# Self attention: one product per round, turns first, values and output in high and low parts; finer waits among the experts

## The edit

- `self_part`: round 0 has `turn_o(b-2)`, `copy_o` and `q(b+1)` ahead of the exponentials; round 1 `k(b+1)`; round 2 `v(b+1)`; round 3 `turn_x(b+2)`, `copy_x`, `evict_v(b+1)` and `wo(b-2)`. The turns move from the round's end to right behind the scores, and each round has one big product. Normed rows are made one round ahead, `add_x` and `store_x` come in round 0. For the last batch `wo` and `add_x` come in round 1.
- `v` and `wo` go through `three`: 12 products in fp32r in place of 4 in fp32. `low_xt` and `low_ot` are new: an ACT copy (high part) behind the exponentials and a POOL subtraction (low part) per batch for each of the two row operands. `Wv` and `Wo` are split once, before the first round, by ACT and DVE.
- Memory for it: low parts take the place of the raw operands (`raw_and_low`); `cx` has one buffer, `load_c` waits for the split of the one before, `norm_m` for the rotations of the one before (`p_r`); `zt` shares memory with later tiles (DVE's first `rotate` waits for the zero transfers), `OS` no longer shares with `qA` and its neighbours.
- Experts: PE waits ahead of each quarter of the gate and up products and ahead of the down products for just the pieces that these read. `UNITS` puts one single behind every sixth pair, the last behind the 96th; before, one about every seven, the last at the very end.

```diff
-UNITS = [u for p in range(NPAIR) for u in [p] + list(range(NPAIR + p * NONE // NPAIR, NPAIR + (p + 1) * NONE // NPAIR))]
+UNITS = [u for p in range(NPAIR) for u in [p] + ([NPAIR + p // 6] if p % 6 == 5 and p < 6 * NONE else [])]
...
         do("scores", m)
         do("tops", m)
         if u == 0:
+            do("turn_o", b - 2)
+            do("copy_o", b - 2)
+            do("q", b + 1)
+        if u == 1:
+            do("k", b + 1)
+            if b - 2 == NB - 1:
+                do("wo", b - 2)
+        if u == 2:
             do("load_x", b + 3)
-            do("evict_v", b)
-            do("copy_o", b - 2)
-            do("wo", b - 2)
-        if u == 1:
-            do("q", b + 1)
-        if u == 2:
-            do("k", b + 1)
+            do("v", b + 1)
         if u == 3:
-            do("v", b + 1)
+            do("turn_x", b + 2)
+            do("copy_x", b + 2)
+            do("evict_v", b + 1)
+            if b - 2 < NB - 1:
+                do("wo", b - 2)
         do("exps", m)
+        if u == 0:
+            do("low_ot", b - 2)
+        if u == 3:
+            do("low_xt", b + 2)
         do("weigh", m - 1)
         do("values", m - 2)
         do("turned", m - 1)
         do("copy_aw", m - 1)
         do("scaled", m - 2)
-        if u == 0:
-            do("turn_x", b + 1)
-            do("copy_x", b + 1)
+        for a, when in ((b - 3, 0), (b - 2, 1)):
+            if u == when and (when == 0 or a == NB - 1):
+                do("add_x", a)
+                do("store_x", a)
         if u == 1:
-            do("add_x", b - 2)
-            do("store_x", b - 2)
+            do("evict_q", b + 1)
             do("square", b - 1)
+            do("stats", b + 2)
         if u == 2:
-            do("evict_q", b + 1)
+            do("evict_k", b + 1)
             do("mean_square", b - 1)
             do("rms", b - 1)
-            do("stats", b + 2)
+            do("norm_x", b + 2)
         if u == 3:
-            do("evict_k", b + 1)
             do("norm_o", b - 1)
-            do("turn_o", b - 1)
-            do("norm_x", b + 2)
...
             def v(b):
                 pe.wait_ge(S["a_qA"], b + 1)
                 pe.wait_ge(S["v_qB"], b + 1)
+                pe.wait_ge(S["l_xl"], b + 1)
+                if b == 0:
+                    pe.wait_ge(S["v_ws"], 1)
                 for c in range(4):
-                    e = pe.matmul(bank(5), xT[:, c, :], WA[:, 2, c, :], start=(c == 0), stop=(c == 3))
+                    e = three(bank(5), lambda p: XTS[:, p, c, :], lambda p: WBL[:, 0, c, :] if p else WH[:, 0, c, :],
+                              c == 0, c == 3)
...
             def wo(b):
-                pe.wait_ge(S["a_oT"], b + 1)
-                pe.wait_ge(S["v_kT"], min(b + 3, NB))
+                pe.wait_ge(S["l_oo"], b + 1)
+                pe.wait_ge(S["v_kT"], min(b + 4, NB))
...
             def s2(n):
-                if n == 0 or ITEMS[n - 1][3] < k:
-                    pe.wait_ge(S["v_sp"], 6 * k + 6)
...
                 for w in range(2):
                     for c in range(4):
+                        if c % 2 == 0 and (n == 0 or ITEMS[n - 1][3] < k):
+                            pe.wait_ge(S["v_sp"], 6 * k + 2 * w + c // 2 + 1)
...
             def s4(n):
+                    if c != 1 and (n == 0 or ITEMS[n - 1][3] < k):
+                        pe.wait_ge(S["v_sp"], 6 * k + 5 + c // 2)
...
         def _(act):
+            def low_xt(b):
+                act.wait_ge(S["a_xT"], 2 * b + 1)
+                if b:
+                    act.wait_ge(S["p_v"], b)
+                act.activation(XTS[:, 0, :, :], xT[:, :, :], ACT.Copy).then_inc(S["a_xT"], 1)
...
+            for w in range(2):
+                act.activation(WH[:, w, :, :], WB[:, w, :, :], ACT.Copy).then_inc(S["a_ws"], 1)
             self_part(self_step, cross_step)
...
         def _(dve):
+            for w in range(2):
+                dve.wait_ge(S["a_ws"], w + 1)
+                dve.tensor_tensor(WBL[:, w, :, :], WB[:, w, :, :], WH[:, w, :, :].bitcast(f32),
+                                  ALU.subtract).then_inc(S["v_ws"], 1)
             self_part(self_step, cross_step)
...
         def _(pool):
+                if name == "low_xt" and 0 <= n < NB:
+                    pool.wait_ge(S["a_xT"], 2 * n + 2)
+                    pool.tensor_tensor(XTS[:, 1, :, :], xT[:, :, :], XTS[:, 0, :, :].bitcast(f32), ALU.subtract
+                                       ).then_inc(S["l_xl"], 1)
```

More of the change, by code:

```diff
@@ L328, in sb, with raw_and_low @@
             return stack.enter_context(nc.sbuf_tensor(name, shape, dt))
+        def raw_and_low(stack, name, shape):
+            with ExitStack() as own:
+                raw = sb(own, name, shape)
+            return raw, sb(stack, name + "L", shape, f32r)
         S = {n: top.enter_context(nc.semaphore("s_" + n)) for n in SIGNALS}
@@ L486, in bank0, with three @@
                 zero["free"] = (S[signal], count)
+            def three(out_, lh, rh, first, last):
+                pe.matmul(out_, lh(0), rh(0), start=first, stop=False)
+                pe.matmul(out_, lh(0), rh(1), start=False, stop=False)
+                return pe.matmul(out_, lh(1), rh(0), start=False, stop=last)
             def scores(m):
@@ L568, in wo @@
             def wo(b):
-                pe.wait_ge(S["a_oT"], b + 1)
-                pe.wait_ge(S["v_kT"], min(b + 3, NB))
+                pe.wait_ge(S["l_oo"], b + 1)
+                pe.wait_ge(S["v_kT"], min(b + 4, NB))
+                if b == NB - 1:
+                    pe.wait_ge(S["v_x1"], b)
+                if b == 0:
+                    pe.wait_ge(S["v_ws"], 2)
                 for c in range(4):
-                    e = pe.matmul(bank(6), oT[:, c, :], WA[:, 3, c, :], start=(c == 0), stop=(c == 3))
+                    e = three(bank(6), lambda p: oTL[:, c, :] if p else OTH[:, c, :], lambda p: WBL[:, 1, c, :] if p else WH[:, 1, c, :],
+                              c == 0, c == 3)
                 e.then_inc(S["p_wo"], 1)
@@ L633, in last @@
                 apply(2 * b + hh, 3)
[L635 to L639, removed]
             def rotate(b, kq, pm):
@@ L678, in join @@
                 for hh in range(2):
-                    e = three(bank(0), lambda p: WOS[:, p, hh, :], lambda p: OS[:, b % 2, p, hh, :], hh == 0, hh == 1)
+                    e = three(bank(0), lambda p: WOL[:, hh, :] if p else WOH[:, hh, :], lambda p: OS[:, b % 2, p, hh, :], hh == 0, hh == 1)
                 e.then_inc(S["p_wx"], 1)
@@ L802, in copy_x, with low_ot @@
                 if b:
+                    act.wait_ge(S["p_k"], b)
+                    act.wait_ge(S["l_xl"], b)
+                act.activation(xT[:, :, :], bank(0), ACT.Copy).then_inc(S["a_xT"], 1)
+            def low_xt(b):
+                act.wait_ge(S["a_xT"], 2 * b + 1)
+                if b:
                     act.wait_ge(S["p_v"], b)
-                act.activation(xT[:, :, :], bank(0), ACT.Copy).then_inc(S["a_xT"], 1)
+                act.activation(XTS[:, 0, :, :], xT[:, :, :], ACT.Copy).then_inc(S["a_xT"], 1)
+            def low_ot(b):
+                act.wait_ge(S["a_oT"], 2 * b + 1)
+                act.activation(OTH[:, :, :], oT[:, :, :], ACT.Copy).then_inc(S["a_oT"], 1)
             def evict_q(b):
@@ L847, in split_w @@
             def split_w():
[L848 to L849 removed]
+                for to, src in ((WXH, WX), (WVH, WV), (WOH, WO)):
+                    act.activation(to[:], src[:], ACT.Copy).then_inc(S["a_ws"], 1)
             def self_step(name, n):
@@ L854, in self_step @@
                         {"exps": exps, "copy_aw": copy_aw}[name](n)
-                elif name in ("copy_x", "evict_q", "evict_v", "square", "copy_o") and 0 <= n < NB:
+                elif name in ("copy_x", "evict_q", "evict_v", "square", "copy_o", "low_xt", "low_ot") and 0 <= n < NB:
                     if name == "square" and n == 2:
                         split_w()
-                    {"copy_x": copy_x, "evict_q": evict_q, "evict_v": evict_v, "square": square, "copy_o": copy_o}[name](n)
+                    {"copy_x": copy_x, "low_xt": low_xt, "low_ot": low_ot, "evict_q": evict_q, "evict_v": evict_v, "square": square, "copy_o": copy_o}[name](n)
             def maxima(b, hh):
@@ L1117, in split_w @@
             def split_w():
-                for k, (to, src) in enumerate(((WXS, WX), (WVS, WV), (WOS, WO))):
-                    dve.wait_ge(S["a_ws"], k + 1)
-                    dve.tensor_tensor(to[:, 1], src[:], to[:, 0].bitcast(f32), ALU.subtract).then_inc(S["v_ws"], 1)
+                for k, (low, raw, high) in enumerate(((WXL, WX, WXH), (WVL, WV, WVH), (WOL, WO, WOH))):
+                    dve.wait_ge(S["a_ws"], k + 3)
+                    dve.tensor_tensor(low[:], raw[:], high[:].bitcast(f32), ALU.subtract).then_inc(S["v_ws"], 1)
             def self_step(name, n):
@@ L1157, in rotate @@
                 dve.wait_ge(S["p_r"], 4 * b + w + 1)
+                if b == 0 and w == 0:
```

(9 more changed lines are left out.)

79 lines of the change are left out of this document (41 added, 38 removed).

## The computation

```
x = x + self_attention(layernorm(x))      # differential: 16 heads of 2 softmaxes, causal, rms per head, @ Wo
x = x + cross_attention(layernorm(x), c)  # channels = 128 rows, 8 heads, rotary, weights 128x128
x = x + experts(layernorm(x))             # 32 experts, 6 of them per row out of 2 groups of 8, plus a shared one
```

## Where the time went without the edit

| | us |
|---|---|
| median of 3 runs | 4385.17 (4384.62 to 4393.76) |
| profiled execution, its own time | 4393.72 |
| its span | 4391.9 |
| PE busy | 4050.0 (92%) |
| DVE busy | 2868.6 (65%) |
| ACT busy | 2328.9 (53%) |
| POOL busy | 1650.1 (38%) |
| TensorE's granted clock, mean | 0.976 |

### Its profile

The page is one execution under the profiler, slowest core; times in us unless marked ns, Lnnn a source line. Parts: engine busy times, 40 slices in busy tenths (PEclk is TensorE's granted clock), DMA queues, the critical chain, the costliest instruction groups (busy, mean ns, idle before and its releaser), DMA issues.

```text
span 4391.9 us, 74598 instructions
## 1 busy us (share of the span) xinstructions
PE 4050.0 (92%) x24954; PEld 3100.6 (71%) x24954; DVE 2868.6 (65%) x6049; ACT 2328.9 (53%) x5392; POOL 1650.1 (38%) x2127
## 2 busy tenths in 40 slices
PE   7999999987899999999849999999999999999999
PEld 5677677763444444444349999988898999998998
DVE  3555555556788887888636777777777777775333
ACT  3555555554666666666614555555555555553111
POOL 0111111123455555555324555555555555553110
PEclk9999999987999999999869999999999999999999
DMA  4000000003333333333136888888888888886221
GB/s 175 20 21 20 16 20 20 18 15 99 107 110 109 111 110 108 110 109 109 61 110 191 245 246 243 243 245 248 247 247 241 244 247 245 239 249 186 95 86 58
DMA packets 289225, 617.50 MB, mean 141 GB/s; under 512 B 71584, under 2 KB 80160, under 8 KB 288848
## 3 DMA queue, kind: packets, MB, share of 16 engines
q1 hardware_dynamic: 221136, 453.83, 31.4%
q0 software_dynamic: 67136, 157.86, 15.0%
q10 hardware_dynamic: 576, 1.05, 0.1%
HBM read 461.81 MB, written 150.21 MB: 139 GB/s over the span
## 4 chain that ended last, share of the span: by engine, by line
PE 77%; DVE 11%; issue 4%; POOL 3%; ACT 2%; DMA 1%; SPq 1%; another core or an unknown queue 0%; DVEq 0%; ACTq 0%; POOLq 0%
PE ps L637 16%; PE ps L639 15%; PE ps L638 14%; PE ps L519 6%; DVE NM L1139 5%; PE ps L627 4%; PE ps L734 3%; PE ps L572 3%; PE ps L477 3%; PE ps L610 3%; PE ps L506 3%; PE ps L760 2%; PE ps L590 2%; PE ps L558 2%; POOL MR L1482 2%
## 5 line engine op out<-in xcount | busy, mean ns | idle before, releaser
L637 PE MATMUL ps<-WG,XT 128*128 128x352 f32 x2416 | 810.0, 335 | 72.3 <-issue 53.9
L639 PE MATMUL ps<-WG,XT 128*128 128x352 f32 x2416 | 783.9, 324 | 0.0
L638 PE MATMUL ps<-WG,XT 128*128 128x352 f32 x2416 | 781.4, 323 | 0.0
L1139 DVE TENSOR_REDUCE NM<-ps 128x2 f32<-128x1024 f32 x512 | 621.8, 1217 | 219.0 <-PE ps L590 215.3
L873 ACT ACTIVATE PX<-ps 128x1024 f32<-128x1024 f32 x512 | 522.0, 1019 | 275.9 <-PE ps L610 211.6
L1599 POOL DMA_INDIRECT sum<-YO,TI x238 | 394.0, 1655 | 723.2 <-issue 638.3
L1330 DVE TENSOR_TENSOR HS<-ps,HS 128x352 f32<-128x352 f32 x302 | 158.4, 525 | 631.8 <-ACT HS L1000 444.2
L637 PEld LDWEIGHTS ps<-WG,XT 128*128 128x128 f32 x2416 | 458.5, 190 | 100.3 <-issue 81.3
L825 ACT ACTIVATE PA<-ps,nb 128x128 f32<-128x128 f32 x1024 | 359.5, 377 | 279.9 <-DVE nb L1053 279.9
L1000 ACT ACTIVATE HS<-ps 128x352 f32<-128x352 f32 x302 | 140.2, 464 | 688.3 <-PE ps L639 686.6
L638 PEld LDWEIGHTS ps<-WG,XT 128*128 128x128 f32 x2416 | 461.2, 191 | 0.0
(11 more groups left out here) (245 smaller groups left out, 8623.0 us busy)
## 6 DMA issues: line engine op xcount, KB each, us to landing
WL<-in_w_gate SPq DMA_DIRECT2D x127, 704.0 KB
WL<-in_w_up SPq DMA_DIRECT2D x127, 704.0 KB
DL<-in_w_down SPq DMA_DIRECT2D x127, 512.0 KB
kq_parts<-HL SPq DMA_DIRECT2D x64, 512.0 KB, 3.0
KS<-kq_parts SPq DMA_DIRECT2D x384, 64.0 KB
QS<-kq_parts SPq DMA_DIRECT2D x384, 64.0 KB
DL<-in_w_down SPq DMA_DIRECT2D x127, 192.0 KB
CB<-sum POOLq DMA_DIRECT2D x64, 256.0 KB, 3.1
```

Of the source, the lines that this page charges most:

```text
L637: pe.matmul(out_, lh(0), rh(0), start=first, stop=False)
L638: pe.matmul(out_, lh(0), rh(1), start=False, stop=False)
L639: return pe.matmul(out_, lh(1), rh(0), start=False, stop=last)
L1139: dve.tensor_reduce(NM[:, g % 2, qc, p:4:2], ps[:, 512 * bk:512 * bk + 1024].rearrange("p (i k) -> p i k", k=512), AX.X, ALU.max, negate=T ...
```

## A guess before measuring

Self attention was taken as a TensorE queue in program order with two holes, the experts' idle time as waits of a set's first product. Self attention -97 and experts -47 make -144, forecast 4240; 8-in-10 range 4215 to 4300.

## Measured

Run time went down by 3.7%.

The kernel after takes 4224.69 us (median of 4 runs, 4219.99 to 4228.73). Its ratio to the kernel before is 0.9631, with a 95% interval of 0.9614 to 0.9648: about 160 us less. The forecast was 4240, and -144. The profiled executions went from a span of 4391.9 to 4226.9, so 165.0 less, and this can be cut at two landmarks. The first maximum of the cross attention on DVE starts at 900.5 instead of 1005.2 (-104.7), its last at 2049.2 instead of 2159.9 (-110.7), and the rest of the span brings 54.3 more. So the self attention gave 104.7 (97 forecast), the seam and the cross attention 6.0 (0 forecast), the experts 54.3 (47 forecast).

A forecast was written before the change was run, and what follows sets the result against it.

The forecast's parts named there:

- the turns: Self attention: both turns moved from the rounds' ends to behind the scores, forecast to gain 2.06 us per batch.
- the products: Self attention: values and output as twelve fp32r products in 2.85 us, not four fp32 in 3.54; gain 1.38 per batch.
- The wait for `norm_x`: Self attention, round 3: the moved turn of the normed rows waits for VectorE, 0.15 us per batch, between 0 and 0.5.
- The start: Before the first batch: splitting `Wv` and `Wo` costs 6 us, 3 net after the first rounds, between -1 and 7.
- The cross attention: One context buffer and `norm_m` waiting for the rotations: both waits end long before, so 0, between -1 and 3.
- The experts: First product of a set, line 637: a wait per half matrix closes its holes, -47 us, ends -20 and -55.
- What was late next: Experts, behind singles: `HT`, behind the down subtractions in VectorE's queue, delays the down product by 0.3 us (0 to 1).
- B: Half of the self attention's gain: products at 0.297 or a new wait in place of the old; 4288, chance 19%.
- C: The experts' wait only moves: `HT` comes 2 us late and singles win nothing; about 4274, chance 5%.
- D: Self attention: new GpSimd subtractions hold up VectorE's sums through the shared port pair; 4276, without slack 4314; chance 2%.
- E: Self attention: rounds 2 and 3 lose array work and TensorE's clock falls to the lower level; slower, 4590, chance 4%.
- F: No change: the self attention's rounds are held by an unseen chain; 4385 less little, chance 2%.

## Afterwards

### Why the prediction was right, point by point

*The reason held.* The self attention is a TensorE queue in program order: what was taken off that queue came off the period, 3.56 of 29.19 against the forecast 3.44. From round 8 to round 124 (mask products at 95.15 and 944.46 before, 93.25 and 842.47 after) that brought 100.1, against 99.8 forecast; 29 times 3.56 would be 103, but two early batches took 28.7 in the kernel after, with granted clocks of 0.88 and 0.94, and two some 30.5 and 30.8 in the kernel before. The two theories are now priced apart: the turns 2.12 by two single runs (2.06 forecast), the products 1.28 by one run (1.38 forecast). That leaves 0.16 per batch that no run assigns. The estimate that twelve products stand at the distance of the nine, 0.232, was near: 2.90 against 2.85 (the first takes 0.32 to 0.34, the others 0.23).

*The wait for `norm_x`* was put at 0.15. It is there, with no idle time on the products and 0.22 on the weight load before the turn (4.5 us in 20 waits from 300 to 800); taking it away gave 0.10 per batch.

*The start* was put at 3 lost, and it was 1.9 won. DVE's first statistics are 5.8 later, as forecast with 6, and the mask product of round 0 is 5.4 later. But the mask product of round 8 is 1.9 earlier: rounds 0 to 7 gave 7.3 back, two whole periods of 3.56, where the forecast counted periods only from round 8 on and gave these rounds about 3. That the splits cost about 6 is shown by the run that moves them. The end, put at 0, gave the last 2.7 of the 104.7; why, no run shows. The mask products' first starts before and after, and round 8's:

```profile
L500 PE MATMUL ps<-mkb,idb x26: 376/379/631, 38.3 to 124.5; 128*128 128x512 bf16 x26
...
95.15 0.59 PE L500 MATMUL ps<-mkb,idb 128*128 128x512 bf16 x2
```

```profile
43.75 0.59 PE L527 MATMUL ps<-mkb,idb 128*128 128x512 bf16 x2
...
93.25 1.06 PE L527 MATMUL ps<-mkb,idb 128*128 128x512 bf16 x2
```

*The cross attention* was put at 0 and gave 6.0. The windows from some 3 us behind the first maximum on have clocks of 0.80 for 57 us and then 1.00 for 40; before, at the same distance, 0.73 and 0.91. So the slower clock at the seam was shorter and by these windows cost some 8 us less. Which of the edits does that was not tried.

*The experts* were put at -47 and gave -54.3. The mechanism was the forecast one, from both sides of the undoing. The term was mis-sized, because it was read from PE's waits, and those leave out what the products' modelled ends cover. The weight loads' own waits, in the kernel before:

```profile
PEld ps L637 <- issue: 81.3, 125, 6.8
...
PEld ps L734 <- DMA XI<-x_normed,TI: 3.2, 6, 1.1
...
PEld ps L637 <- DVE HT L1336: 1.5, 1, 1.5
```

So nearly every set's first product had waited, not 33 of them. By these rows: 81.3 - 2.7 = 78.6 gone; 27.7 - 3.2 for `XI` and 12.8 - 1.5 for `HT` came back, 35.8; net 42.8. (The products' rows make it 29.9: 53.9 - 2.5 gone, 16.4 - 0.9 and 7.3 - 1.3 back.) Most of the rest is TensorE's clock in the first 200 us and the last of the paired units: by windows it stood at half for some 42 us before (0.88, 0.98 and 0.86 of 100, 100 and 50 us) and some 24 after (0.91, 1.00, 0.97, and 0.97 of 50 us at 2744), which costs about 9 us less. Sum 52. That -47 came so near was in part luck: the forecast let some 51 go and 4.5 come back, these rows show 78.6 and 35.8, and the two errors nearly cancel.

*What was late next.* `HT` was, 0.30 to 0.35 at each single, as the sum had it; the prediction also named idle time there as a sign of being wrong, and by that sign alone it would have been misjudged. The gathered rows were not foreseen: behind most singles their transfer lands up to 1.8 after TensorE wants to turn them. In the kernel before, the long wait for the splits had hidden that: with coarse waits in the kernel after it is hidden again.

*The rivals.* B: twelve products in 2.90 and a wait of 0.1, so neither half came true. C: the wait did move in part, but to the gather more than to `HT`, and it took some 25 of a larger gain. D: DVE was not held up; its weighted sum at 506.98 took 1.14 under POOL's power of 2.91 from 505.25, as in the earlier trace rows, and between 300 and 800 each of the sum's four parts took 345 to 353 ns (344 to 352 before). The pair that D named hardly meets, though: in this batch the new subtractions (1.26 from 510.33, 1.27 from 516.43) lie beside steps of DVE that read PSUM, not beside its sums. E: the clock stayed at 1.00 between 300 and 800; but the run with both turns late shows that its mechanism is near, two holes in 4 us. F: the period says no.

### What to carry to other kernels

Where one engine runs its list in program order without a free moment, price a change by what it takes off that list, period by period; per batch that sum held within a few per cent here (3.44 forecast, 3.56 measured). Read the waits of the weight loads (PEld), not only those of the products, whose modelled ends cover short ones. When a long wait goes, look for every step that it had sheltered, here a gather that became 25 us of a new one. Put holes apart rather than together: here two of 0.8 within 4 us cost 5.1 per batch, while each turn alone cost 0.9 and 1.2.

### What the runs showed that was not expected

One cause of the late gather is in the trace, though no run tried it by itself. POOL makes the row numbers in small steps. In 13 of 173 records between 2200 and 3400 the subtraction of line 1636 lay beside one of DVE's low-part subtractions, and it took 1.70 us in the mean; in the other 160 it took 0.61, never over 0.78. POOL and then DVE in order of time, behind a single unit and in the next item:

```profile
2308.39 1.89 POOL L1636 TENSOR_TENSOR tg<-EI,CST 128x1 f32<-128x1 f32 x1
...
2311.05 1.07 POOL L1642 DMA_INDIRECT XI<-x_normed,TI  x1 [0.32 <-DVE YO L1410]
...
2314.36 0.76 POOL L1636 TENSOR_TENSOR tg<-EI,CST 128x1 f32<-128x1 f32 x1
```

```profile
2308.56 1.69 DVE L1337 TENSOR_TENSOR WG<-WL,WG 128x704 fp32r<-128x704 f32 x2 [0.16 <-ACT WG L1017]
```

```profile
2317.83 0.75 PE L764 MATMUL ps<-CST,XI 128*128 128x128 f32 x4 [1.04 <-DMA XI<-x_normed,TI]
```

The step ends at 2310.28, where DVE's pair ends (2310.25), and the turn then waits 1.04 for the gather. The Trainium skill, "SBUF — State Buffer", section "Who interferes with whom", says that such a VectorE instruction and GpSimd hold their shared ports one at a time. The prediction weighed this rule for VectorE as the one held up, and the trace showed no price there; for GpSimd as the one held up these rows agree with it. It is not the whole cause: of TensorE's 17 waits for gathered rows between 2200 and 3400, 11 follow such a long step (9.9 of 14.0 us), but two of the longest, 1.67 at 2415.20 and 1.34 at 2948.25, do not, and the step is some 1.1 longer where the longest wait is 1.75. What makes up the rest stays open.
